# Edge chunks of 2048 edges in 16 gathers in place of 1664 edges in 13, in a graph network on one core

### Which function is being tuned?

```python
def _gat_conv(x, W, att_src, att_dst, b, src, dst):
    h = (x @ W).reshape(n, HEADS, HID)              # 4 heads of 64
    a_s = jnp.einsum('nhc,hc->nh', h, att_src)
    a_d = jnp.einsum('nhc,hc->nh', h, att_dst)
    e = jax.nn.leaky_relu(a_s[src] + a_d[dst], NEG_SLOPE)
    m = jax.ops.segment_max(e, dst, num_segments=n)
    ex = jnp.exp(e - m[dst])
    denom = jax.ops.segment_sum(ex, dst, num_segments=n)
    alpha = ex / denom[dst]
    msg = h[src] * alpha[:, :, None]
    out = jax.ops.segment_sum(msg, dst, num_segments=n)
    return out.reshape(n, HEADS * HID) + b
...
    msg = x[src] * edge_weight[:, None]
    seg = edge_type * N + dst
    sums = jax.ops.segment_sum(msg, seg, num_segments=R * N)
    cnt = jax.ops.segment_sum(jnp.ones_like(edge_weight), seg, num_segments=R * N)
    h = sums / jnp.maximum(cnt, 1.0)[:, None]
    out = jnp.einsum('rnc,rco->no', h.reshape(R, N, C), weight)
    out = out + x @ root + bias
...
h = jnp.maximum(_layernorm(x, axis=-1), 0.0)
x = x + _L0_gnn_ref(h, edge_index, ...)             # _gat_conv, elu, _gat_conv, elu (6250 extra loops)
h = jnp.maximum(_layernorm(x, axis=-1), 0.0)
x = x + _L1_gnn_ref(h, edge_index, edge_type_8, edge_weight, ...)
```

### Which lines change?

A chunk has 16 tiles in place of 13, so 212,500 edges make 104 chunks in place of 128. The parts in which VectorE scales the rows grow from 4, 4 and 4 tiles to 5, 5 and 5, with one tile left to ScalarE as before; the transposed one-hot tiles go 8 and 8 to two banks in place of 7 and 6. The plan of steps fills up the chunks that are not there.

```diff
--- before.py
+++ after.py
@@ -45,7 +45,7 @@
 BIG = 1e30
 TINY = 1e-30
 
-TILES = 13
+TILES = 16
 CHUNK = TILES * P
 N_CHUNKS = -(-N_EDGES // CHUNK)
 GROUP = 3
@@ -59,7 +59,7 @@
 NP = NODE_TILES * P
 TAIL = N_NODES // P
 RING = 4
-DVE_PARTS = ((0, 4), (4, 8), (8, TILES - 1))
+DVE_PARTS = ((0, 5), (5, 10), (10, TILES - 1))
 ACT_TILE = TILES - 1
 MAX_TURNS = -(-(N_CHUNKS + N_NODES // P) // RING)
 MAX_STEPS = (MAX_TURNS + 2) * RING
@@ -92,7 +92,7 @@
 
 
 def build(nc, x, records, firsts, lasts, ewt, W1, as1, ad1, b1, W2, as2, ad2, b2, Wr, root, rbias, out):
-    assert N_CHUNKS == P
+    assert N_CHUNKS <= P
 
     def dram(name, shape, dt):
         return nc.dram_tensor(name, shape, dt, kind="Internal").ap()
@@ -122,7 +122,7 @@
 
         def picked(n, u):
             if n < 2:
-                return bank[2][0:1, 160:160 + width[n]]
+                return bank[2][0:1, 192:192 + width[n]]
             return bank[3 + 2 * (u % 2)][0:1, D:2 * D]
 
 
@@ -354,8 +354,8 @@
 
         @block.sync
         def _(sp):
-            sp.dma_start(ends_i[0:1, 0, :], firsts).then_inc(s_ends, 16)
-            sp.dma_start(ends_i[0:1, 1, :], lasts).then_inc(s_ends, 16)
+            sp.dma_start(ends_i[0:1, 0, 0:N_CHUNKS], firsts).then_inc(s_ends, 16)
+            sp.dma_start(ends_i[0:1, 1, 0:N_CHUNKS], lasts).then_inc(s_ends, 16)
             for t, W in ((wx[0], W1), (wx[1], W2)):
                 sp.dma_start(t[:, :, 0:D], W.rearrange("(k p) n -> p k n", p=P)).then_inc(s_wload, 16)
             for q, a in enumerate((as1, ad1, as2, ad2)):
@@ -642,7 +642,7 @@
 
                 def hot_transposed(step):
                     act.wait_ge(s.hotT, step + 1)
-                    for half, (t0, t1) in enumerate(((0, 7), (7, TILES))):
+                    for half, (t0, t1) in enumerate(((0, 8), (8, TILES))):
                         last = a.activation(
                             onehot_T[:, t0:t1, :],
                             bank[half].bitcast(BF16)[:, 0:(t1 - t0) * P].rearrange("p (t m) -> p t m", m=P), ACT.Copy)
@@ -794,7 +794,7 @@
                 def transpose_hot(step):
                     pe.wait_ge(s.hotb, step + 1)
                     for t in range(TILES):
-                        b, o = (0, t) if t < 7 else (1, t - 7)
+                        b, o = (0, t) if t < 8 else (1, t - 8)
                         last = t_.transpose(bank[b].bitcast(BF16)[:, o * P:(o + 1) * P], onehot_b[:, t, :], identb[:])
                     last.then_inc(s.hotT, 1)
 
@@ -923,7 +923,8 @@
 
 
             B, E_, NW, CUM, CUX, V = range(6)
-            do(v.tensor_copy(ends[:], ends_i[:]))
+            do(v.memset(ends[:], float(N_NODES)))
+            do(v.tensor_copy(ends[:, :, 0:N_CHUNKS], ends_i[:, :, 0:N_CHUNKS]))
             do(v.memset(ends[0:1, 0, 0:1], 0.0))
             do(v.tensor_copy(plan[0:1, B, :], ends[0:1, 0, :]))
             do(v.tensor_scalar(plan[0:1, E_, 0:P - 1], ends[0:1, 0, 1:P], -1.0, None, ALU.add))
@@ -956,7 +957,7 @@
             do(v.tensor_scalar(base_of[:, 1:MAX_STEPS + 1], hot[:, 0, :], float(N_NODES), None, ALU.add))
             do(v.tensor_copy(prev_i[0:1, 1:MAX_STEPS], base_of[0:1, 1:MAX_STEPS]))
             do(v.memset(prev_i[0:1, 0:1], N_NODES))
-            do(v.tensor_scalar(step_i[0:1, 0, :], bank[1][0:1, 0:MAX_STEPS], float(P), None, ALU.mult))
+            do(v.tensor_scalar(step_i[0:1, 0, :], bank[1][0:1, 0:MAX_STEPS], float(N_CHUNKS), float(P), ALU.min, ALU.mult))
 
             dve.wait_ge(s_wload, 16 * 9)
             for n in range(2):
```

### Where does the old version spend its time?

One profiled execution on the slowest core, in us unless ns is written; L12 is line 12 of the kernel. 1 busy time (PEld: TensorE's weight loads), 2 busy tenths in 40 slices (PEclk: granted clock), 3 DMA queues, 4 the chain that ended last, 5 costly groups with the idle time before them and its releaser, 6 DMA issues.

```text
span 7639.2 us, 104400 instructions
## 1 busy us (share of the span) xinstructions
PE 5609.3 (73%) x26418; PEld 3706.2 (49%) x26418; DVE 4805.1 (63%) x12794; ACT 2836.0 (37%) x5578; POOL 4769.7 (62%) x5026
## 2 busy tenths in 40 slices
PE   6677777777776667777777777899967777777777
PEld 4444544544444445445445444344445555555555
DVE  5566766766667666666666666553355555656565
ACT  2344444444443434444444443555522222222222
POOL 0577777777771077777777777000077777777776
PEclk9788888888887778888888888999978888888888
DMA  5444444444443444444444444566544444444444
GB/s 138 112 118 117 117 117 116 117 118 116 117 117 101 115 116 116 117 117 117 117 117 117 117 116 112 192 236 223 207 131 130 132 132 131 130 132 132 131 130 123
DMA packets 659748, 994.09 MB, mean 130 GB/s; under 512 B 256003, under 2 KB 487301, under 8 KB 647045
## 3 DMA queue, kind: packets, MB, share of 16 engines
q0 software_dynamic: 239616, 668.26, 32.2%
q1 hardware_dynamic: 323476, 156.63, 8.1%
q10 hardware_dynamic: 96624, 168.86, 5.8%
HBM read 783.57 MB, written 209.73 MB: 130 GB/s over the span
## 4 chain that ended last, share of the span: by engine, by line
POOL 51%; PE 19%; issue 19%; DMA 6%; DVE 3%; ACT 1%; SPq 1%; POOLq 0%; ACTq 0%; DVEq 0%
POOL shared L518 31%; POOL shared L523 20%; PE psum L783 8%; PE psum L817 6%; DMA shared<-node_rows,record 2%; PE psum L772 2%; DMA win_ad<-a_dst_parts 2%; DMA relation_rows<-shared 1%; PE psum L798 1%; DMA shared<-in_x 1%; PE psum L751 1%; PE psum L842 0%; PE psum L838 0%; ACT shared L607 0%; PE psum L832 0%
## 5 line engine op out<-in xcount | busy, mean ns | idle before, releaser
L518 POOL DMA_INDIRECT shared<-node_rows,record x3328 | 3188.7, 958 | 1567.3 <-issue 996.3
L817 PE MATMUL psum<-shared,onehot 128*128 128x272 f32 (+2 forms) x9984 | 3124.6, 463 | 406.8 <-DVE shared L1353 406.8
L817 PEld LDWEIGHTS psum<-shared,onehot 128*128 128x128 f32 x9984 | 2165.1, 228 | 973.9 <-DVE shared L1353 429.2
L523 POOL DMA_INDIRECT shared<-relation_rows,row_i x1664 | 1573.8, 946 | 1285.0 <-DVE row_i L1229 778.4
L823 PE MATMUL psum<-ident,edge_ends 128*128 128x128 f32 x258 | 116.5, 451 | 1145.7 <-DVE edge_ends L1264 1143.5
L1325 DVE TENSOR_TENSOR shared<-shared,psum 128x1024 f32<-128x1024 f32 x768 | 891.7, 1216 | 1.2
L641 ACT ACTIVATE onehot_b<-onehot 128x1664 bf16<-128x1664 f32 x391 | 621.5, 1589 | 349.6 <-DVE onehot L1198 348.0
L1198 DVE TENSOR_TENSOR onehot<-keyf,psum 128x1664 f32<-128x1664 f32 x391 | 738.0, 1888 | 13.5
L783 PE MATMUL psum<-wrel,n_hT 128*128 128x512 f32 x1584 | 699.7, 595 | 6.9 <-ACT n_hT L574 6.9
L1353 DVE TENSOR_TENSOR shared<-shared,psum 128x1024 f32<-128x1024 f32 x384 | 456.5, 1217 | 391.9 <-DMA shared<-relation_rows,row_i 391.9
L662 ACT ACTIVATE acc_sb<-psum 128x272 f32<-128x272 f32 (+2 forms) x384 | 150.1, 391 | 1417.6 <-PE psum L817 1417.6
(11 more groups left out here) (194 smaller groups left out, 6157.2 us busy)
## 6 DMA issues: line engine op xcount, KB each, us to landing
relation_rows<-shared ACTq DMA_DIRECT2D x99, 1024.0 KB, 3.9
shared<-node_rows,record POOLq DMA_INDIRECT x3328
shared<-relation_rows,row_i POOLq DMA_INDIRECT x1664
node_rows<-shared SPq DMA_DIRECT2D x66, 396.0 KB, 3.0
shared<-edge_sums SPq DMA_DIRECT2D x66, 396.0 KB, 4.7
shared<-in_x SPq DMA_DIRECT2D x66, 384.0 KB, 3.7
edge_sums<-acc_sb ACTq DMA_DIRECT2D x128, 136.0 KB
edge_sums<-acc_sb ACTq DMA_DIRECT2D x128, 132.0 KB
```

Of the source, the lines that this page charges most:

```text
L518: g.indirect_dma_start(out=rows[:, u, t, 0:TABLE], out_offset=None, in_=tables[n][:, :], in_offset=bass.IndirectOffsetOnAxis(ap=src_i[:, u ...
L523: g.indirect_dma_start(out=rows[:, u, t, 0:D], out_offset=None, in_=yrows[:, :], in_offset=bass.IndirectOffsetOnAxis(ap=row_i[:, u, t:t + ...
L817: product = t_.matmul(bank[6 + u % 2][:, 0:w], onehot[:, u, t, :], rows[:, u, t, 0:w], start=(t == 0), stop=last)
```

### How long did it take before?

| | before |
|---|---|
| time, median of 3 runs | 7652.47 us (7649.84 to 7659.39) |
| profiled execution's own time | 7641.07 us |
| its span | 7639.2 us |
| busy PE, DVE, ACT, POOL | 5609.3 (73%), 4805.1 (63%), 2836.0 (37%), 4769.7 us (62%) |
| granted TensorE clock, mean | 0.828 |
| DMA | 994.09 MB, 130 GB/s; software queue (gathers) 239616 packets |
| chain that ended last | POOL 51%, PE 19%, issue 19%, DMA 6%, DVE 3% |

### Faster or slower?

The kernel needs nearly the same time, 0.31% more.

The kernel after takes 7677.59 us, the median of 8 runs (7675.4 to 7681.31), beside 7654.1 us for the kernel before in as many runs. That is +23.5 us; the ratio is 1.0031 with a 95% interval of 1.002 to 1.0042. The profiled execution after took 7678.04 us with a span of 7676.2 us. The profiled execution before, 7641.07 us, lies 13 us under the median of before, so the two traces are further apart (37.0 us of span) than the timed runs.

What follows compares the result with a forecast made beforehand. The prediction took each edge pass to be bound by GpSimd's serial gathers, unchanged in number. Drains of +10 us and a gather saving of -7 us summed to +3 us, so 7655 us, range 7635 to 7685 us.

Steps and rivals of the forecast that it cites:

- the window: In each pass, a chunk overflowing its 128-node window adds 64 gathers, 241 us in all, giving 7894 us; slower had 0.21.
- GpSimd sets the pace, and the number of gathers stays: In all three edge passes, GpSimd issues gathers one after another without waiting on data; 1664 a pass, unchanged.
- the 571.0 us of waits that were taken for node stages: GpSimd's other waits, 571.0 us beside 778.4 us, counted as node stages that the change leaves alone.
- The 24 steps of fixed work that fell away in a pass: On the other engines, transposes, scans, factor rows, carry, window loads and stores fall away, all hidden behind the gathers.
- The longer drain, 3.5 us a pass and 10 us in all: At each pass's end, half of the 30 us from last gather to store grows by 3/13, adding 10 us in all.
- The excess of the gathers comes once per step at a fixed price, so fewer steps save 7 us: In passes one and two, gathers average 12 ns above pass three; at 0.16 us a step, 48 fewer steps save 7 us.

### Why was the prediction right, and which step of it failed?

The forecast was 7655 us, no change, in a range of 7635 to 7685 us. The time was 7677.59 us, inside the range, but on the slow side of it: +23.5 us, ratio 1.0031 (1.002 to 1.0042), where +3 us had been summed up. It is not within the 0.2% that had been given 0.70; "slower" had been given 0.21, and for another reason (the window). That the time lies in the range is in part luck: the range stood wider than its terms, none of which gave a time near 7678 us.

**The main cause.** Of the 23.5 us, about 12 come from gathers that VectorE's two sequence scans hold up, and about 11 remain without the scans, most of them what a longer step adds at the end of a pass. In the traces, the time by which gathers of passes one and two exceed the ordinary one went from 42.1 to 54.5 us, +12.4. With the scans changed to read one operand from PSUM, that excess fell to 2.0 us (16 tiles) and 3.2 us (13 tiles), and the kernel with 16 tiles was then 10.7 us slower than the one with 13 (7614.28 and 7603.61 us).

**GpSimd sets the pace, and the number of gathers stays: right.** There are 3328 and 1664 gathers in both traces, each followed by 0.30 us of issue, with no wait on data inside a pass. (One reading was off without harm: the 571.0 us of waits that were taken for node stages held 55 of these 0.30 us gaps, so passes one and two took 4200 us in the trace and not 4185.) The 24 steps of fixed work that fell away in a pass bought nothing: TensorE's busy time went from 5609.3 to 5293.2 us and VectorE's from 4805.1 to 4475.4 us, and none of these 300 us each came back in the time.

**The window holds: right.** The way to a slower kernel that the prediction named, a chunk that overflows its 128 nodes and brings 64 more gathers in each pass, did not occur.

**The longer drain, 3.5 us a pass and 10 us in all: right in mechanism and nearly in size.** The drain is the time from the last gather of a pass to the store of its sums. It grew from 30.3 to 34.1 us in pass one and from 29.7 to 32.7 us in pass two; in pass three, from the last gather to the end of the kernel, it grew from 17.4 to 19.5 us. That is 8.9 us together. In the two traces with the scans out of the way it is 8.5 us (3.7, 3.1 and 1.7) of 9.4 us of span; their timed runs differ by 10.7 us. A single drain is good to about 1 us: in a second trace of the unchanged kernel that of pass one was 29.0 us. The first gather of all came 2.1 us later, but in that second trace it came 4.5 us later than in the first, so this is not shown to be a part of the change.

**The excess of the gathers comes once per step at a fixed price, so fewer steps save 7 us: this step failed.** The 0.16 us a step was right for the kernel before (0.165 us by single gathers). The prediction took it as a constant without asking what makes it. After the change it was 0.262 us a step, so 208 steps cost 54.5 us and not the 34 us of 208 x 0.165. The term was -7 us and measured +12.4 us.

What makes it can be read from the single gathers. Of the 42.1 and 54.5 us, 38.6 and 52.2 us belong to gathers that start while one of the two sequence scans is running. Such a gather ends late by about r - 0.2 us, where r is what the scan still has to run, and with r under 0.2 us it is not late:

```
r when the gather starts   gathers, mean lateness (us)
                           before       after        scans read PSUM (16 tiles)
under 0.2 us               59, 0.00      4, 0.00     102, 0.00
0.2 to 0.3 us              61, 0.076    none          10, 0.00
0.3 to 0.4 us              59, 0.204    85, 0.165      1, 0.00
0.4 to 0.5 us              43, 0.255    71, 0.303     70, 0.00
0.5 to 0.6 us              32, 0.345    42, 0.357     23, 0.00
0.6 to 0.7 us              none          4, 0.434    none
```

Left out are five gathers that started in the first 0.1 us of a scan (one before, four after). They were not late; beside the four, the scan itself took 0.81 us in place of 0.73.

The scans begin at a nearly fixed distance behind the last gather of the step before, and the gathers run on at 1.25 us each, so the two stay in step with each other over a whole pass. In the typical (median) step of pass one the first scan starts 7.70 us after that gather's start before, and 8.53 us after it in the kernel with 16 tiles. The 0.8 us are the three multiplies ahead of the scans, which grew from 1.22 to 1.48 us each (the page before, then the page after):

```profile
L1325 DVE TENSOR_TENSOR shared<-shared,psum 128x1024 f32<-128x1024 f32 x768 | 891.7, 1216 | 1.2
...
L1326 DVE TENSOR_TENSOR shared<-shared,psum 128x1280 f32<-128x1280 f32 x624 | 890.7, 1482 | 0.7
```

That moved the scans from a place where many steps had no gather held for long (143 gathers over 100 ns too long in 256 steps) to one where nearly every step has one (203 in 208 steps). A control confirms that it is the place: with nothing but one small copy put ahead of the scans, which then start 9.37 us behind in pass one and 8.97 us in pass two, the kernel with 16 tiles had 30.7 us of excess in place of 54.5, and its ratio to the kernel before was 0.9997 (0.9988 to 1.0007).

That it is the scan's second SBUF operand which holds the gather is shown by a pair of kernels with 16 tiles that differ in nothing else: both copy `seq_c`, the first operand of the scans, to PSUM. With `seq_c` read from PSUM the kernel took 7614.28 us, with it read from SBUF 7639.65 us; and with the gather starting 0.25 us into the scan in both, it took 0.95 and 1.19 us. Nor is it VectorE at work as such: the multiplies, on all 128 partitions and longer than the scans but with one of their operands in PSUM, were running 0.2 us after the start of 699 gathers before and 648 after, and none of these was more than 12 ns late. The Trainium skill says in "SBUF — State Buffer", section "Who interferes with whom", that a DVE instruction with two SBUF inputs contends with a GpSimd instruction that reads SBUF, because its second input comes over the shared read interface; the gather here takes its row numbers from SBUF, and the trace agrees: a mean lateness up to 0.43 us with two SBUF inputs, none with one.

**The difference of the two traces.** They differ by 37.0 us of span, 13.5 us more than the timed runs. The ordinary gather took 946 ns in the one and 949 ns in the other, 15 us over 4992 gathers. In the session of the experiments, where the kernel before measured 7642.64 us, kernels with 13 and with 16 tiles both showed 946 ns. So these 3 ns are not the work of the change. Whether the kernel before had 949 ns in the runs against which it was timed was not seen in a trace; its median there, 11.5 us higher, fits it.

### What carries over to other kernels?

Where GpSimd's stream of gathers sets the time and the number of gathers stays, the work that a larger chunk saves on the other engines is hidden behind the gathers; here it bought nothing. What was left here were effects of about ten microseconds each: the drain, and what delays a gather. If the mean of an instruction that sets the pace lies above its median, look at single ones and at what runs beside the long ones before calling the excess a fixed price per step. It can depend on how two streams are aligned, and a change of tile size shifts that alignment. Taking the second SBUF operand off the short VectorE instructions that meet the gathers was worth 39 us to the kernel with 13 tiles (7642.64 to 7603.61 us), more than the chunk size moved in either direction.

### What did the runs show of the hardware?

- A VectorE scan over only 4 partitions and 256 columns, 0.68 to 0.74 us long, held a gather of GpSimd that started beside it by what the scan still had to run, less 0.2 us (up to 0.45 us). With one of its SBUF operands in PSUM it held none, over 104 gathers that started with 0.2 to 0.6 us of a scan to go, and the two scans still took 0.74 and 0.68 us.
- The ordinary gather of 128 rows was 946 ns in five traces and 949 ns in the sixth, over all three passes of it. Over 4992 gathers such a small difference is 15 us, 0.2% of this kernel, as large as the effects in question, so times are to be compared with the kernel before on the same chip.
